# States of linear attention: values as the fixed operand, four heads side by side, then transposed

**Profile.** One profiled execution on the slowest core, in us unless ns is written; L12 is line 12 of the kernel. 1 busy time (PEld: TensorE's weight loads), 2 busy tenths in 40 slices (PEclk: granted clock), 3 DMA queues, 4 the chain that ended last, 5 costly groups with the idle time before them and its releaser, 6 DMA issues.

```text
span 885.8 us, 25494 instructions
## 1 busy us (share of the span) xinstructions
PE 858.6 (97%) x8624; PEld 663.0 (75%) x8624; DVE 650.1 (73%) x1908; ACT 572.1 (65%) x1105; POOL 365.7 (41%) x476
## 2 busy tenths in 40 slices
PE   5999999999998999999999999999998999999997
PEld 3565656566666888888888888888986777777775
DVE  6787888955566766766766767776649888888885
ACT  3666666655456665665555665666545898898885
POOL 5433453800001122322221222222117998898894
PEclk9999999999999999999999999999999999999999
DMA  8000000000005444444444444444410000000000
GB/s 239 19 1 2 1 2 1 13 0 0 0 0 119 98 114 110 123 116 115 120 121 110 102 108 112 105 104 108 119 35 18 25 24 12 24 24 12 24 24 24
DMA packets 50883, 53.73 MB, mean 61 GB/s; under 512 B 12112, under 2 KB 30032, under 8 KB 50832
## 3 DMA queue, kind: packets, MB, share of 16 engines
q1 hardware_dynamic: 49536, 53.04, 23.3%
q10 hardware_dynamic: 1296, 0.01, 0.1%
HBM read 9.52 MB, written 4.69 MB: 16 GB/s over the span
## 4 chain that ended last, share of the span: by engine, by line
PE 89%; DVE 4%; ACT 4%; issue 1%; DMA 1%; POOL 1%; POOLq 0%; DVEq 0%; SPq 0%; ACTq 0%
PE bank L1687 13%; PE bank L1704 7%; PE bank L1463 6%; PE bank L1666 6%; PE bank L1511 6%; PE bank L1416 5%; PE bank L1418 5%; PE bank L1417 5%; PE bank L1644 5%; PE bank L1575 3%; PE bank L1577 3%; PE bank L1576 3%; PE bank L1411 3%; PE bank L1654 2%; PE bank L1455 2%; PE bank L1424 2%
## 5 line engine op out<-in xcount | busy, mean ns | idle before, releaser
L1687 PEld LDWEIGHTS bank<-qf,kf 64*128 64x128 f32 x2048 | 128.0, 187 | 19.9 <-DVE kf L1277 7.8
L1687 PE MATMUL bank<-qf,kf 64*128 64x128 f32 x2048 | 139.5, 278 | 2.7 <-DVE kf L1277 0.4
L615 ACT ACTIVATE qf<-bank 128x512 f32<-128x512 f32 x128 | 69.2, 594 | 38.8 <-PE bank L1644 38.8
L808 POOL TENSOR_TENSOR ez<-two,z 128x32 f32<-128x32 f32 x16 | 93.5, 5842 | 1.3 <-DVE z L1201 0.6
L782 POOL TENSOR_TENSOR var_eps<-mean_var,eps_tile 128x4 f32<-128x4 f32 x48 | 14.9, 311 | 190.5 <-DVE mean_var L986 190.5
L1234 DVE TENSOR_TENSOR aw_odd<-bank,causal 128x512 f32<-128x512 f32 x128 | 79.6, 684 | 5.6 <-PE bank L1687 4.3
L827 POOL TENSOR_TENSOR anTl<-xnT,anTh 128x512 fp32r<-128x512 f32 x14 | 18.0, 1284 | 153.8 <-ACT anTh L663 153.8
L519 ACT CAST qk_stack<-qf 128x512 fp32r<-128x512 f32 x126 | 78.0, 619 | 2.5
L1184 DVE TENSOR_TENSOR qk_stack<-qf,qk_stack 128x512 fp32r<-128x512 f32 x94 | 63.9, 694 | 20.1 <-ACT qk_stack L519 18.8
L841 POOL TENSOR_TENSOR ctxnT<-ctxv,rden 128x512 f32<-128x512 f32 x15 | 19.3, 1285 | 127.1 <-DMA rden<-inverse_sums 127.1
L658 ACT ACTIVATE ctxT<-bank,delta_col 128x512 f32<-128x512 f32 x32 | 22.0, 689 | 75.6 <-PE bank L1711 75.6
(11 more groups left out here) (255 smaller groups left out, 2351.1 us busy)
## 6 DMA issues: line engine op xcount, KB each, us to landing
qk_stack<-qk_high SPq DMA_DIRECT2D x128, 128.0 KB, 2.7
qk_stack<-qk_low SPq DMA_DIRECT2D x128, 128.0 KB, 2.7
ctxv<-ctxT SPq DMA_DIRECT2D x32, 128.0 KB
out_x<-x_all SPq DMA_DIRECT2D x16, 256.0 KB, 2.3
rden<-inverse_sums SPq DMA_DIRECT2D x30, 128.0 KB
x_all<-in_L_attn_x SPq DMA_DIRECT2D x7, 512.0 KB, 7.0
x_all<-in_L_attn_x SPq DMA_DIRECT2D x2, 256.0 KB, 4.8
w_clean<-in_L_ffn_W SPq DMA_DIRECT2D x2, 256.0 KB, 5.0
```

The costliest lines, as they stand in the source:

```text
L615: nc.scalar.activation(to[:, :], src[y][:, :], ACT.Relu).then_inc(feat_ready, 1)
L808: nc.gpsimd.tensor_tensor(ez[:, :, :], two[:, :, :], z[:, :, :], ALU.pow).then_inc(ez_ready, 1)
L1687: last = mm(DIAG_BANK[b][e][:, at:at + P], k[rows, cols], q[rows, cols], start=True, stop=True)
```

**Starting point.**

- Time, median of 3 runs: 887.27 us (886.94 to 888.0)
- Profiled execution, its own time / its span: 887.49 us / 885.8 us
- TensorE matmuls busy: 858.6 us (97% of the span)
- VectorE / ScalarE / GpSimd busy: 650.1 / 572.1 / 365.7 us
- Chain that ended last, by engine: PE 89%, DVE 4%, ACT 4%
- State sum (L1666), 32 calls: 59.8 us busy, 6% of that chain
- VectorE, 128x512 from PSUM to SBUF with one operand (L1277): 689 ns each
- ScalarE, copy of the state (L642) from the 64x128 halves: two copies in 0.55 us

**Reference program.**

```python
# for each chunk; H=16 heads, D=8, M=64
qp = relu(einsum('bhtd,hdm->bhtm', q_ch, proj))
kp = relu(einsum('bhtd,hdm->bhtm', k_ch, proj))
ctx_hist  = einsum('bhtm,bhmd->bhtd', qp, kv_state)
norm_hist = einsum('bhtm,bhm->bht', qp, k_state)
aw = einsum('bhtm,bhsm->bhts', qp, kp) * mask            # causal inside the chunk
ctx_intra, norm_intra = einsum('bhts,bhsd->bhtd', aw, v_ch), aw.sum(-1)
out = (ctx_hist + ctx_intra) / (norm_hist + norm_intra + DELTA)[..., None]
new_kv = kv_state + einsum('bhtm,bhtd->bhmd', kp, v_ch)  # the state of keys and values
new_k  = k_state + kp.sum(2)
```

**Change tried.** The state sum takes 32 columns of values (one head, one parity) as the fixed operand and streams the 64 key features of that head. Four heads fill the four groups of 32 output partitions, so the state comes out transposed (values on partitions, features along the columns), in 16 matmuls of 64 columns instead of 8 of 32. VectorE copies it to SBUF (`state_rows`), TensorE transposes it with two 128x128 transposes into the same PSUM bank, and ScalarE copies the result in one instruction instead of two. TensorE's program has two other pieces of work between the sum and the transposes in group 2, and one projection between them in group 0. `state` gets memory of its own, and the memset that prepared the old place goes. In the last tile the inversion of the sums of the tile before stands in group 2 instead of group 3.

```diff
 # state_summed (TensorE)
-                    pairs = v_aug[par][:, 2 * b, :].rearrange("p (e w) -> p e w", e=2)
-                    for j in range(HG):
-                        at, to = (o * HG + j) * VW, (b * HG + j) * VW
-                        last = mm(dst[:, to:to + VW].rearrange("p (e w) -> p e w", e=2),
-                                  key_rows[o][:, j // 2, b, (j % 2) * P:(j % 2 + 1) * P], pairs[:, :, at:at + 2 * D],
-                                  start=True, stop=True)
+                    for e in range(2):
+                        for j in range(HG):
+                            at, to = e * 2 * HG * VW + (o * HG + j) * VW, b * P + e * M
+                            last = mm(dst[j * VW:(j + 1) * VW, to:to + M], v_aug[par][:, 2 * b, at:at + VW],
+                                      key_rows[o][:, j // 2, b, (j % 2) * P + e * M:(j % 2) * P + (e + 1) * M],
+                                      start=True, stop=True, tile_position=(0, j * VW))
+                last.then_inc(rows_psum, 1)
+            def state_transposed(i, o, dst):
+                pe.wait_ge(rows_ready, SETS * i + o + 1)
+                for b in range(NSEQ):
+                    last = nc.tensor.transpose(dst[:, (NSEQ + b) * P:(NSEQ + b + 1) * P], state_rows[:, b, :], ident[:, :])
                 last.then_inc(state_psum, 1)
...
 # contexts (TensorE)
-                        last = mm(C_BANK[j * VW:(j + 1) * VW, cols], state[:, b, j, :], qf[4 * o + j][:, cols],
+                        last = mm(C_BANK[j * VW:(j + 1) * VW, cols], state[:, b, j * VW:(j + 1) * VW], qf[4 * o + j][:, cols],
...
 # jobs (TensorE)
                     qk_projected(i + 1, 0, C_BANK)
+                    if not first:
+                        state_transposed(i - 1, 1, JOB_BANK)
                     pe.wait_ge(xnTh_step, i + NT + 2)
                     qk_projected(i + 1, 1)
+                if g == 0 and last:
+                    state_transposed(i - 1, 1, JOB_BANK)
...
                         projected(i - 2, WOUT_BANK)
+                    state_transposed(i, 0, C_BANK)
                     if not last:
                         pe.wait_ge(qk_low_ready, 2 * (i + 2))
                         xn_transposed(i + NT + 2)
...
 # the first tile of the second feed-forward (TensorE)
                 if first:
+                    state_transposed(NT - 1, 1, YTOK_BANK)
                     contexts(NT - 1, 1, 1)
...
 # state_kept (ScalarE)
-                for e in range(2):
-                    rows, cols = slice(e * M, (e + 1) * M), slice(e * 2 * D, (e + 1) * 2 * D)
-                    nc.scalar.copy(state[rows, :, :, cols].rearrange("p b j w -> p (b j) w"),
-                                   src[rows, 0:NSEQ * HG * VW].rearrange("p (r w) -> p r w", w=VW)[:, :, cols]
-                                   ).then_inc(state_ready, 1)
+                nc.scalar.copy(state[:, :, :], src[:, NSEQ * P:2 * NSEQ * P].rearrange("p (b w) -> p b w", b=NSEQ)
+                               ).then_inc(state_ready, 1)
...
 # VectorE
+            def state_rows_kept(i, o, src, first=False):
+                dve.wait_ge(rows_psum, SETS * i + o + 1)
+                if not (first and o == 0):
+                    dve.wait_ge(state_psum, SETS * i + o)
+                V.tensor_copy(state_rows[:, :, :], src[:, 0:NSEQ * P].rearrange("p (b m) -> p b m", b=NSEQ)
+                              ).then_inc(rows_ready, 1)
...
                 for g in range(GROUPS):
+                    if g == 0 and not first:
+                        state_rows_kept(i - 1, 1, JOB_BANK)
+                    if g == 2:
+                        state_rows_kept(i, 0, C_BANK, first)
...
+                    if g == 2 and last:
+                        sums_inverted(i - 1)
                     diag_masked(i, g, first)
...
-                    if g == 3 and not first:
+                    if g == 3 and not (first or last):
                         sums_inverted(i - 1, second)
+                    if g == 3 and last:
+                        state_rows_kept(i, 1, YTOK_BANK)
...
 # GpSimd: the old place of the state is no longer cleared
-                pool.wait_ge(feat_w_ready, 2)
-                nc.gpsimd.memset(wqk_t[:, :, :], 0.0).then_inc(late_step, 1)
```

More of the change, by code:

```diff
@@ L169, in macaron_kernel @@
         prob = sb("prob", [P, 2, SUB])
-        state = wqk_t[:, :, :].rearrange("p b (j w) -> p b j w", w=VW)
         qf = [sb(f"qf{i}", [P, T]) for i in range(4)]
@@ L221, in macaron_kernel @@
         qf += [sb(f"qf{i}", [P, T]) for i in range(4, 2 * GROUPS)]
+        state = sb("state", [P, NSEQ, HG * VW])
+        state_rows = sb("state_rows", [P, NSEQ, P])
         key_rows = [sb(f"key_rows{o}", [P, 2, NSEQ, 2 * P]) for o in range(SETS)]
@@ L341, in macaron_kernel @@
         kt_psum = sem("kt_psum")
+        rows_psum = sem("rows_psum")
         state_psum = sem("state_psum")
@@ L344, in macaron_kernel @@
         kt_ready = sem("kt_ready")
+        rows_ready = sem("rows_ready")
         state_ready = sem("state_ready")
@@ L765, in attention_constants @@
                 nc.gpsimd.memset(delta_rows[:, :], 0.0).then_inc(late_step, 1)
-                pool.wait_ge(feat_w_ready, 2)
-                nc.gpsimd.memset(wqk_t[:, :, :], 0.0).then_inc(late_step, 1)
-                pool.wait_ge(late_step, 6)
+                pool.wait_ge(late_step, 5)
                 nc.gpsimd.affine_select(out=causal[:, :], in_=causal[:, :], compare_op=ALU.is_ge, fill=0.0, base=0,
@@ L774, in attention_constants @@
                 nc.gpsimd.memset(delta_rows[:, 1:P:2], DELTA).then_inc(late_step, 1)
-                pool.wait_ge(late_step, 10)
+                pool.wait_ge(late_step, 9)
                 nc.gpsimd.memset(var_eps[:, :], 0.0).then_inc(late_ready, 1)
@@ L1706, in contexts @@
                                    tile_position=(0, j * VW), skip_group_check=True)
-                pe.wait_ge(state_ready, 2 * (SETS * i + o + 1))
+                pe.wait_ge(state_ready, SETS * i + o + 1)
                 for b in range(NSEQ):
@@ L1775, in attn_body @@
                         else:
-                            pe.wait_ge(state_ready, 2 * SETS * i)
+                            pe.wait_ge(state_ready, SETS * i)
                     scores(i, g, not (last and g == 3))
```

**Predicted.** TensorE was taken to bound the attention stage; 0.95 us a tile, 15 us over 16 tiles, less 2 us for waits, plus half a microsecond for earlier inversion, made 13.5 us of gain: 873.8 us, range 866 to 880 us.

**After the run.** New time over old: 1.0151, so slower.

The changed kernel takes 901.61 us (median of four, 898.38 to 902.22) against 887.63 us before: a ratio of 1.0151, with a 95% interval of 1.0133 to 1.0168. It is 14 us slower. The forecast was 873.8 us, with a range of 866 to 880 us.

The account below looks back on a forecast made before the run.

Parts of the forecast that it names:

- TensorE bounds the attention: Attention stage: TensorE is busy 238.57 of 240 us, VectorE has 71 us to spare, so less TensorE work shortens the end.
- The condition: Attention stage: work taken from TensorE shortens the end only as long as no new wait replaces it.
- 0.85 us for the matmuls and 0.27 for the transposes: State sum: sixteen matmuls at 0.85 us and two transposes at 0.27 replace 1.71 us, saving about 0.6 us a sum.
- The bound by streaming alone: State sum: sixteen 64-column matmuls take at most about 1.1 us, half of that if streaming alone sets it.
- the row that the forecast used: Profile row of the state's use in the contexts: eight matmuls of 128 streamed columns in 0.55 us, 0.069 us each.
- TensorE would wait 0.2 us: Group 0: VectorE's copy lands at about 491.4, TensorE stands 0.2 us, and about 0.35 us of the saving is kept.
- 2 us lost to new waits: Whole kernel: 2 us taken off the gain for waits that appear as VectorE fills up.
- 0.5 us from the earlier inversion: End of the kernel: half a microsecond added to the gain for the sums inverted sooner.
- The other side: Attention tiles: the added link stalls TensorE a microsecond beyond the saving per tile, ending at 903 us; slower given 0.05.
- both places of the link: Groups 0 and 2 of each tile, where the added link runs from TensorE to VectorE and back.
- 13.5 us of gain: Whole kernel: 15 us over 16 tiles, less 2 us for waits, plus half a microsecond for the earlier inversion.
- The sign: Whole kernel: faster by over 0.2%, given a chance of 0.91.

**Why the prediction was wrong.**

**The main cause.** The kernel became slower because TensorE's loop over two attention tiles, grown from 1570 to 1714 instructions by the change, had to fetch its instructions anew in every pass. At each of its five jumps back TensorE stood for about 3.4 us before the first matmul (16.8 us in all). From about there on it worked at half clock (0.51 granted) for about 6.8 us, and within that time it stood 1.0 us more in the state sum (5.2 us in all). Six passes took 310.9 us, against 288.9 before the change. With the same loop only moved, by 160 instructions ahead of TensorE's first work that test a semaphore already set, they took 273.6 us, with no packets on TensorE's instruction queue from the second pass on: 37.3 us were lost to this. Which rule decides that one place stalls and another doesn't is left open: by the places as reckoned and a count of the instruction blocks that the loop touches, the loop of the kernel before should have stalled in one of two new places tried, and it ran clear in both. 22.0 us of the loss are the waits, and the other 15 us fit the half clock: by an estimate, five stretches of 6.8 us at half speed lose 14 us beside the waits within them, and 17 us at most. With the loop written out the kernel took 869.36 us, 2.1% less than before.

The Trainium skill, on its page "Runtime: NRT & Kernel Launch", section "Instruction fetch mechanics", says that an engine holds a small store of instructions refilled in blocks of 16 KiB, and that a taken branch to a place no longer held waits for a fetch. The trace agrees as to the blocks, with 16.4 KB a packet, and as to the wait, with 3.4 us at a jump. The same section of the Trainium skill puts a jump's reach at a window of two pages; in the kernel before, the loop of 1570 instructions, 6.1 such blocks, jumped back for 250 us without a packet, and the measurement decides.

**TensorE bounds the attention, so work taken from it shortens the end, as long as no new wait replaces it.** This held for the work: in the changed kernel with its loop moved, a pass of two tiles took 45.6 us against 48.2 before. The condition is the step that failed. New waits were put at 0.2 us a tile for VectorE's copy of the state's rows and at 2 us in all beside that, all of them for VectorE; that TensorE's program has to be supplied, and that the change added 144 instructions to a loop, was in none of the terms. The wait for instructions, with the half clock behind it, cost 37.3 us in the six passes.

**The state sum: 0.85 us for the matmuls and 0.27 for the transposes.** Too high. They took 0.59 and 0.22 us, so 0.9 us a sum came off, not 0.6. The bound by streaming alone, half of 1.1 us, was nearly reached. With 64 streamed columns a matmul took 0.037 us; with 128 it took 0.069 in the row that the forecast used, and 0.055 in the contexts' matmuls just ahead of it (two in 0.11 us, 473.08 to 473.19). So halving the columns took off between a third and a half.

**In group 0 TensorE would wait 0.2 us for VectorE's copy of the state's rows.** The wait was there, at about the forecast size: of the 0.90 us that came off the sum, 0.70 are kept here. This is group 0 in the changed kernel with its loop moved:

```profile
466.39 0.65 PE L1682 MATMUL bank<-key_rows,v_aug 128*32 128x64 f32 x32
466.98 0.51 PE L1431 MATMUL bank<-anTh,wqk_h 128*128 128x512 f32 x1
467.03 0.54 DVE L1247 RECIPROCAL inverse<-sums 128x64 f32<-128x64 f32 x1
...
467.49 0.36 DVE L1240 COPY state_rows<-bank 128x256 f32<-128x256 f32 x1
...
467.91 0.44 PE L1691 MATMUL bank<-ident,state_rows 128*128 128x128 f32 x2
468.10 0.48 PE L1431 MATMUL bank<-anTh,wqk_h 128*128 128x512 f32 x1
...
468.97 0.74 PE L1660 MATMUL bank<-qk_stack,proj_parts 64*128 64x512 f32 x4
```

VectorE comes to its copy right after the reciprocal, as forecast. The kernel before, at the end of group 2 and in group 0:

```profile
481.26 0.73 PE L1644 MATMUL bank<-qk_stack,proj_parts 64*128 64x512 f32 x4
...
489.54 1.87 PE L1666 MATMUL bank<-v_aug,key_rows 128*128 128x32 f32 x16
...
492.82 0.73 PE L1644 MATMUL bank<-qk_stack,proj_parts 64*128 64x512 f32 x4
```

From the state sum to the features TensorE takes 2.58 us (466.39 to 468.97) where it took 3.28 before (489.54 to 492.82), so 0.70 us is kept there, not 0.35.

**2 us lost to new waits, 0.5 us from the earlier inversion.** From the state sum to the features 0.70 us is kept in group 0 and 0.88 in group 2 (4.10 us before, 3.22 after), 1.58 us a tile. With the loop moved the passes gave 1.3 us a tile, so about 0.3 us a tile, 4 to 5 us in 16 tiles, goes to other places. Two are seen: the key tokens ahead of each state sum take 0.67 us to the next line where they took 0.58, twice a tile, and the scores wait for VectorE's key features (3.1 us in all). Behind the loop TensorE waits for VectorE at two more places, 1.3 and 0.8 us, where the kernel before has no such waits. Beside the copy's wait in group 0, the new waits for VectorE so come to about 5 us, not 2. The earlier inversion was mis-sized too: with the loop written out and the inversion late again the kernel took 872.92 us, against 869.36 with the early one, 3.6 us. Its term counted the inversion alone. With the late inversion TensorE waits 3.1 us for GpSimd in the first tile of the second feed-forward, and GpSimd had stood waiting for the inverted sums to be transferred; with the early one 0.6 us of that wait are left.

**The other side: stalls at both places of the link, 903 us.** The measured 901.61 us came near that number by luck, as the mechanism is another. The stalls were at the loop's jump, five times, and not at the 32 hand-overs from TensorE to VectorE and back.

**The size of the gain.** By an estimate the kernel without the fault stands at about 866 us: the 876.27 us with the loop moved, less the 10.6 us by which the added instructions delay the attention. The forecast's 13.5 us of gain would have been about 22 us. The sign was lost to 37 us of something that the profile before couldn't show, as its loop wasn't fetched again after the first pass. A count of the loop's instructions would have raised the question, but not settled it, since the loop's place decided too.
